# A four-layer graph network on one core: weight preparation moved into the steps of the neighbour codes, adjacency loaded during the first layer

**Profiler page.** How to read it: one execution, slowest core, us unless ns; L and a number is a source line. 1 busy time by engine, 2 the same in 40 slices (tenths; PEclk the granted TensorE clock), 3 DMA queues, 4 the chain that set the end, 5 groups by cost and what they waited for, 6 DMA issues and landing times.

```text
span 1468.4 us, 31914 instructions
## 1 busy us (share of the span) xinstructions
PE 1365.9 (93%) x13438; PEld 914.5 (62%) x13438; DVE 1119.7 (76%) x1933; ACT 732.8 (50%) x664; POOL 15.5 (1%) x30
## 2 busy tenths in 40 slices
PE   6997767899999999999999999899999999999996
PEld 4544556544444444444344444349999999999996
DVE  6619767799523333888577777679999999999996
ACT  5645878522100000222011111298999999999960
POOL 0010000000000000000000000001000000000000
PEclk9998898899999999999999999999999999999998
DMA  4577999366330001222122333564042140340210
GB/s 129 176 230 235 318 300 282 92 151 153 93 108 29 29 29 29 44 51 53 52 74 79 86 93 107 166 196 147 2 100 57 45 100 21 81 100 16 48 40 20
DMA packets 207270, 152.76 MB, mean 104 GB/s; under 512 B 174714, under 2 KB 174952, under 8 KB 202022
## 3 DMA queue, kind: packets, MB, share of 16 engines
q1 hardware_dynamic: 206874, 149.08, 36.9%
q10 hardware_dynamic: 288, 2.10, 0.3%
HBM read 91.77 MB, written 34.05 MB: 86 GB/s over the span
## 4 chain that ended last, share of the span: by engine, by line
PE 79%; DVE 10%; DMA 7%; issue 2%; ACT 1%; SPq 0%; POOL 0%; DVEq 0%; ACTq 0%; POOLq 0%
PE PS L1485 27%; PE PS L608 27%; PE PS L521 17%; DMA arena<-arena 5%; PE PS L637 2%; DVE rows L1235 2%; PE PS L1398 1%; PE PS L1434 1%; DVE arena L1317 1%; PE PS L482 1%; ACT small L980 1%; PE PS L1449 1%; DVE neigh_code L1066 1%; PE PS L1453 1%; DMA wh_rows<-rows 0%
## 5 line engine op out<-in xcount | busy, mean ns | idle before, releaser
L1485 PE MATMUL PS<-arena,rows 128*128 128x130 f16 x7744 | 448.5, 221 | 15.1 <-DVE rows L1235 15.0
L1485 PEld LDWEIGHTS PS<-arena,rows 128*128 128x128 fp8e5 x7744 | 446.9, 98 | 16.9 <-DVE rows L1235 16.4
L1028 ACT ACTIVATE rows<-arena,small 128x2708 int8<-128x2708 f32 x176 | 432.3, 2539 | 11.8 <-DMA arena<-f_rows 7.4
L608 PE MATMUL PS<-rows,arena 128*128 128x512 f16 x1806 | 394.3, 380 | 5.4 <-DVE rows L370 3.4
L608 PEld LDWEIGHTS PS<-rows,arena 128*128 128x128 bf16 x1806 | 175.6, 98 | 216.2 <-DVE rows L370 3.9
L521 PE MATMUL PS<-arena 128*128 128x512 f16 x1320 | 290.5, 380 | 6.4 <-DMA arena<-arena 6.4
L521 PEld LDWEIGHTS PS<-arena 128*128 128x128 f16 x1320 | 128.3, 98 | 159.4 <-issue 8.2
L422 ACT ACTIVATE small<-small 128x1 f32<-128x1 f32 x88 | 17.6, 200 | 364.0 <-DVE small L319 364.0
L534 DVE TENSOR_SCALAR arena<-neigh_code 128x2816 bf16 (+1 forms) x44 | 71.2, 1618 | 124.8 <-PE PS L608 124.8
L1235 DVE SCALAR_TENSOR_TENSOR rows<-rows,small,neigh_code 128x677 int32<-128x677 int32 x176 | 154.2, 918 | 3.4 <-PE PS L1485 2.5
L1238 DVE SCALAR_TENSOR_TENSOR rows<-rows,neigh_code 128x677 int32<-128x677 int32 x176 | 139.8, 857 | 1.9 <-PE PS L1485 1.9
(11 more groups left out here) (175 smaller groups left out, 1090.4 us busy)
## 6 DMA issues: line engine op xcount, KB each, us to landing
rows<-in_adj SPq DMA_DIRECT2D x21, 1354.0 KB, 7.7
arena<-f_rows SPq DMA_DIRECT2D x8, 1408.0 KB, 9.4
self_rows<-arena SPq DMA_DIRECT2D x22, 256.0 KB, 3.1
arena<-self_rows SPq DMA_DIRECT2D x22, 256.0 KB, 2.6
x_rows<-rows SPq DMA_DIRECT2D x22, 256.0 KB, 2.1
h_rows<-arena SPq DMA_DIRECT2D x22, 256.0 KB, 2.0
arena<-h_rows SPq DMA_DIRECT2D x22, 256.0 KB, 2.9
arena<-x_rows SPq DMA_DIRECT2D x8, 704.0 KB, 8.1
```

What stands on the lines that cost most here:

```text
L608: ins = pe.matmul(PS[:, 6 + s, :], blk[:, s, j, :], Y[:, j, part, :], start=j == 0 and part == 0, stop=j == NT - 1)
L1028: act.activation(signs[:, s % SRING, 0:N], frow[h % 2][:, 0:N], ACT.Sign, bias=nf2[:, h, j:j + 1], scale=-1.0).then_inc(S("l_sign"), 1)
L1485: ins = pe.matmul(PS[:, b, c:c + 2 * OC], near8[:, unit(h, part, j) % RING, i * P:(i + 1) * P], piece[:, j].rearrange("p s c -> p (s c)"), ...
```

**Starting point.**

- time, median of 3: 1472.44 us (1466.55 to 1473.01)
- profiled execution: 1470.53 us, span 1468.4 us
- TensorE busy: 1365.9 us (93%)
- VectorE busy: 1119.7 us (76%)
- ScalarE busy: 732.8 us (50%)
- chain that ended last: PE 79%, DVE 10%, DMA 7%
- page's slices of 36.7 us: the 3rd to the 8th show TensorE below nine tenths

**Reference program.**

```python
h = relu(layernorm(x)); s = where(rowsum(adj) > 0, adj @ h[:, 0], 0)
x = x + relu(h @ w_self.T + s[:, None] * w_neigh.sum(1)[None])
h = relu(layernorm(x)); agg = (mask @ h) / maximum(deg, 1)        # mask = adj > 0
x = x + relu(concat([h @ W_self + b_self, agg @ W_nb + b_nb]) @ W_comb + b_comb)
h = relu(layernorm(x)); keep = mask & (cumsum(mask, 1) <= 64)
xj = leaky_relu(keep @ h / maximum(cnt, 1) @ W_nb2.T + b_nb2)
x = x + leaky_relu(h @ W_line2.T + b_line2) + where(cnt > 0, xj, 0)
h = relu(layernorm(x)); Wh = einsum(h, W3); f1, f2 = Wh . a1, Wh . a2
x = x + elu(softmax(where(mask, leaky_relu(f1 + f2), -9e15)) @ Wh)      # 8 heads of 64
```

**Patch.**

- The adjacency tiles 0, 1 and 2 and the weights that are needed early are loaded between the x tiles of the first layer.
- Before the codes only two matrices (W_line2 and W_nb2) are transposed and split, quarter by quarter straight from PSUM, and W_self is transposed. The two weight products, the bias rows, the transposes of W_nb and the sum row of w_neigh run inside steps 0 to 12 of the codes, in PSUM banks 4 and 5. Their scratch lies in code columns that are written from step 6 or 14 on.
- The running counts use banks 0 to 3, two at a time by turns, instead of banks 0 to 5; their last group stands behind the counts of the next tile. The row sums run two steps ahead in steps 0 to 12 instead of three.
- The halves for the second layer are made in place (`Wt`), no longer stored and loaded.
- w3, a1 and a2 are loaded and the f1/f2 weights made in the first steps of the second layer's aggregation.

```diff
-        raw = [carve(Xf, 8192 * k, [KT, D], f32) for k in range(4)] + [carve(Z, 0, [KT, D], f32)]
-        a12 = carve(Z, 8192, [2, D], f32)
+        raw0 = carve(Xf, 0, [KT, D], f32)
+        raw24 = carve(Z, 8192, [KT, D], f32)
         w3_in = carve(Z, 16384, [KT, D], f32)
-        wn_in = carve(Z, 24576, [KT, D], f32)
-        wc = carve(Vf, 0, [2, KT, D], f32)
-        wT = carve(Vf, 16384, [2, KT, D], f32)
-        wP = carve(Vf, 32768, [KT, D], f32)
-        parts = [carve(Vf, 40960 + 8192 * k, [2, KT, D], f16) for k in range(2)]
-        bcols = carve(Vf, 57344, [KT, P], f32)
-        rcols = carve(Vf, 59392, [KT, P], f32)
-        bcol = carve(Vf, 61440, [2, KT], f32)
-        rsum4 = carve(Vf, 61472, [KT], f32)
-        fw32 = carve(Vf, 61488, [KT, 2 * H], f32)
-        fw_tmp = rcols.rearrange("p a b -> p (a b)")
+        a12 = carve(Z, 24576, [2, D], f32)
+        parts5 = carve(Z, 24576, [2, KT, D], f16)
+        wn_in = carve(Xf, 33792, [KT, D], f32)
+        Vw = Vf.rearrange("p (r c) -> p r c", c=NP // 4)
+        raw1, wc0 = Vw[:, 0:8, 192:448], Vw[:, 8:16, 192:448]
+        wT, wc1 = Vw[:, 0:8, 448:704], Vw[:, 8:16, 448:704]
+        raw3 = wT
+        bcols, rcols = Vw[:, 16:18, 448:704], Vw[:, 18:20, 448:704]
+        bcol = carve(SMALL, 1732, [2, KT], f32)
+        rsum4 = carve(SMALL, 1764, [KT], f32)
+        fw32 = carve(SMALL, 1780, [KT, 2 * H], f32)
...
+        ORDER = [4, 5, 1, 3]
+        MATS = {2: [4, 5], 3: [2]}
 
         def parts_of(m):
 
-            return Wt[:, 0] if m == 0 else parts[m % 2]
+            return Wt[:, 1] if m == 3 else parts5 if m == 5 else Wt[:, 0]
...
+            if l == 1:
+                pe.wait_ge(S("w_lo"), 4 * KT)
+            if l == 2:
+                pe.wait_ge(S("wt"), loaded(2))
...
+                if t == 7:
+                    load_rows(raw3, w_line2, "raw3")
+                if t == 8:
+                    sp.dma_start(raw24, w_nb2.rearrange(by_rows, p=P)).then_inc(S("raw4"), 16)
+                if t == 9:
+                    load_rows(raw1, w_self1, "raw1")
+                if t == 10:
+                    load_rows(wc0, w_comb[0:D, :], "wc0")
+                if t == 11:
+                    load_rows(wc1, w_comb[D:2 * D, :], "wc1")
+                if t == 12:
+                    with nc.allow_non_contiguous_dma(reason="biases as columns"):
+                        sp.dma_start(bcol[:, 0, :], b_self1.rearrange("(t p) -> p t", p=P)).then_inc(S("bcol"), 16)
+                        sp.dma_start(bcol[:, 1, :], b_nb1.rearrange("(t p) -> p t", p=P)).then_inc(S("bcol"), 16)
+                    sp.dma_start(wn_in, w_neigh0.rearrange(by_rows, p=P)).then_inc(S("wn"), 16)
+                    sp.dma_start(biasB[:, :], b_comb.partition_broadcast(P)).then_inc(S("biasB"), 16)
+                if t == 14:
+                    load_adj(0)
+                if t == 16:
+                    sp.wait_ge(S("w_tr"), KT)
+                    load_adj(1)
+                if t == 18:
+                    load_adj(2)
...
+            sp.wait_ge(S("h0_sb"), 1)
+            sp.dma_start(h0_row[:, :], h0T[0:NT, :]).then_inc(S("h0_dram"), 16)
+            sp.wait_ge(S("h0_dram"), 16)
+            sp.wait_ge(S("rcols"), 1)
+            sp.dma_start(h0_all[:, :], h0_row.rearrange("a b -> (a b)")[0:N].partition_broadcast(P)).then_inc(S("h0_all"), 16)
+            store_weights(4, "w_lo", KT)
+            sp.wait_ge(S("w_ps"), 2 * KT)
+            sp.dma_start(raw24, w_nb1.rearrange(by_rows, p=P)).then_inc(S("raw2"), 16)
+            store_weights(5, "w_lo", 2 * KT)
             load_adj(3)
-            sp.wait_ge(S("fw32"), 1)
-            sp.wait_ge(S("rcols"), 1)
-            sp.wait_ge(S("w_tr"), 5 * KT)
+            turn_masks(2)
+            load_adj(4)
+            load_adj(5)
...
-            load_weights(2)
+            load_own(0, 0)
+            load_own(1, 1)
+            for k in range(KT):
+                sp.dma_start(w3_in[:, k, :].rearrange("p (h o) -> p h o", o=O),
+                             w3[:, k * P:(k + 1) * P, :].rearrange("h p o -> p h o")).then_inc(S("w3"), 16)
+            sp.dma_start(a12[:, 0, :], a1.rearrange("h o -> (h o)").partition_broadcast(P)).then_inc(S("a12"), 16)
+            sp.dma_start(a12[:, 1, :], a2.rearrange("h o -> (h o)").partition_broadcast(P)).then_inc(S("a12"), 16)
             sp.dma_start(biasA[:, :], b_line2.partition_broadcast(P)).then_inc(S("bias2"), 16)
             sp.dma_start(biasC[:, :], b_nb2.partition_broadcast(P)).then_inc(S("bias2"), 16)
-            pipeline(sp, [(0, load_own)])
+            for t in range(2, NT):
+                load_own(t, t % 2)
+                if t == 5:
+                    store_weights(2, "w3_lo", 1)
+                    sp.wait_ge(S("w_out0"), 32)
+                    load_weights(2)
...
+            def high(n):
+
+                m, k = ORDER[n // KT], n % KT
+                act.wait_ge(S("w_ps"), high_item(n) + 1)
+                if n == 2 * KT:
+                    act.wait_ge(S("w_out0"), 16)
+                act.activation(parts_of(m)[:, 0, k, :], weight_bank(high_item(n)), ACT.Copy, scale=W_SCALE)\
+                   .then_inc(S("w_hi"), 1)
+
+            def keep_turned(i, k):
+
+                act.wait_ge(S("w_ps"), i + 1)
+                act.activation(row512(wT, k), weight_bank(i).rearrange("p (a b) -> p a b", a=2), ACT.Copy)\
+                   .then_inc(S("w_ev"), 1)
+
+            def weight_act(u):
+                if u < 4:
+                    high(8 + u)
+                elif u in (5, 6):
+                    for k in (2 * (u - 5), 2 * (u - 5) + 1):
+                        keep_turned(17 + k, k)
+                elif 7 <= u < 11:
+                    high(12 + u - 7)
+                elif u == 12:
+                    act.wait_ge(S("w_ps"), 27)
+                    act.activation(biasA[:, :], weight_bank(26), ACT.Copy).then_inc(S("wsum"), 1)
...
-            def code_out(t, s):
-                if t == 0:
-
-                    act.wait_ge(S("w_out0"), 32)
-                    act.wait_ge(S("w_out1"), 48)
-                    act.wait_ge(S("fw_lo"), 1)
-                    act.wait_ge(S("bias1"), 1)
-                for g in range(3):
-                    n = min(8, NT - 8 * g)
-                    if t == NT - 1 and g == 1:
-                        project_act(act, 1, "first high")
-                    act.wait_ge(S("b_cum"), 3 * t + g + 1)
-                    act.activation(V[:, 8 * g:8 * g + n, t * P:(t + 1) * P],
-                                   PSf[:, 2 * g * D:2 * g * D + n * P].rearrange("p (a b) -> p a b", b=P),
-                                   ACT.Relu, scale=-1.0).then_inc(S("b_code"), 1)
-                    if t == NT - 2 and g == 1:
-                        project_act(act, 1, "first deviation")
-            pipeline(act, [(0, code_out), (3, row_sum)], until=NT)
+            def code_out(t, g):
+                n, m = 3 * t + g, min(8, NT - 8 * g)
+                if g == 0 and t == 6:
+                    act.wait_ge(S("w_ps"), 17)
+                if g == 0 and t == 14:
+                    act.wait_ge(S("w_ps"), 27)
+                act.wait_ge(S("b_cum"), n + 1)
+                act.activation(V[:, 8 * g:8 * g + m, t * P:(t + 1) * P],
+                               PSf[:, 2 * (n % 2) * D:2 * (n % 2) * D + m * P].rearrange("p (a b) -> p a b", b=P),
+                               ACT.Relu, scale=-1.0).then_inc(S("b_code"), 1)
+
+            for n in range(2 * KT):
+                high(n)
+            row_sum(0, 0)
+            for k in range(KT):
+                keep_turned(8 + k, k)
+            row_sum(1, 1)
+            for u in range(NT):
+                code_out(u, 0)
+                if u == NT - 1:
+                    project_act(act, 1, "first high")
+                code_out(u, 1)
+                if u == NT - 2:
+                    project_act(act, 1, "first deviation")
+                if u < 13:
+                    row_sum(u + 2, u % 2)
+                    weight_act(u)
+                code_out(u, 2)
+                if u == 13:
+                    row_sum(u + 2, u % 2)
+                if 13 <= u < NT - 3:
+                    row_sum(u + 3, u % 2)
             act.wait_ge(S("iso_ps"), 1)
             act.activation(iso_row[0:NT, :], PS[0:NT, 7, 0:P], ACT.Copy, scale=3.0).then_inc(S("iso_row"), 1)
 
             project_act(act, 1)
+            act.wait_ge(S("w3"), 16 * KT)
...
+            def weight_dve(u):
+                if u < 4:
+                    low(8 + u)
+                elif u == 4:
+                    dve.wait_ge(S("biasB"), 16)
+                    add_bias(16)
+                    bias_columns(1)
+                elif 7 <= u < 11:
+                    low(12 + u - 7)
+                elif u == 11:
+                    add_bias(25)
...
-            dve.wait_ge(S("w_lo"), 3)
+            make_mask(0, 0)
+            dve.wait_ge(S("p_tr"), NT)
+            make_mask(1, 1)
```

(187 more changed lines are left out.)

164 lines of the change are left out of this document (45 added, 119 removed).

**Estimate beforehand.** Preparation was taken to hold back the codes, and TensorE to set the heavy steps after the change. 1472 - 26 (codes end earlier) + 3 = 1449 us, with some mask waits hidden 1447 us; range 1431 to 1463 us.

**After the run.** Run time went down by 1.7%.

| | before | after |
|---|---|---|
| time, median | 1471.95 us (4 runs, 1466.55 to 1473.01) | 1445.96 us (4 runs, 1444.52 to 1450.23) |
| span of the profiled execution | 1468.4 us | 1443.6 us |
| last matmul of the first layer starts | 82.2 us | 85.9 us |
| first running count (step 0) | 143.5 us | 100.2 us |
| last running count (step 21) | 277.9 us | 251.5 us |

The kernel became faster by 26.0 us: ratio 0.9829, 95% interval 0.9808 to 0.985. The starts in the table are the first and last starts of the matmul lines in the two traces.

A forecast was written before the change was run, and what follows sets the result against it.

The forecast's parts named there:

- The start of the codes: Between first layer and neighbour codes: first running count moves from 162 us to near 102 us, 60 us removed.
- The pace before: Code steps of the kernel before: 22 steps from 162 us end near 280 us, about 5.35 us each.
- the way from the end of the first layer: Ahead of the codes after the change: eight transposed quarters, one transposed matrix and h0 through DRAM take 18 to 20 us.
- the last 2 us of the forecast: In the code steps: some of the 32.5 us of mask waits hides behind heavier steps, taking 1449 to 1447 us.
- The stage after: Code steps after: ten at 8.2 us (82 us), twelve at 5.6 to 6 us (70 us), ending at 254 us.
- The f1/f2 weights: Second layer's aggregation, where VectorE now makes them: waiting for w3 may cost 0 to 5 us once.
- The first layer: First layer: weight and adjacency loads between the x tiles may cost it 0 to 3 us.
- The way to the other side: Code steps: two-bank running counts and in-order handovers stretch every step to 9 us; codes end at 300 us, time 1492 us.

**Why the prediction was right in its sum and wrong in two of its terms.**

**Main cause.** The neighbour codes are made in 22 steps, one for each tile of 128 nodes. In each step TensorE counts the tile's mask, which a DMA has transposed, and then forms running counts, which ScalarE turns into codes. The kernel became faster by 26.0 us because this stage starts earlier by more than it grew longer: most of the preparation that stood ahead of it now lies in its steps, in the first layer or in the second layer. The first running count starts at 100.2 us instead of 143.5 us, 43.3 us earlier. The codes then take 16.9 us longer (151.3 instead of 134.4 us from the first to the last running count), because the moved TensorE work now lies in their steps. The net, 43.3 - 16.9 = 26.4 us, is the gain. The stage grew by less than the work that came into it, since the steps before left TensorE idle: it did 34.2 us more work in the stage, and 17.4 us of that went into time that had been idle. Before, it waited 32.5 us for transposed masks while the DMA engines were full (share 1.04 from 180 to 260 us); after, it waited 5.1 us for masks, 5.8 us for ScalarE and 4.0 us for VectorE.

The gain has several parts. With the weight pieces put back in one piece ahead of the first step, 11.9 us of it were lost; with the first three adjacency tiles loaded late, 8.0 us; with the f1/f2 weights (those of the last layer's attention terms) made early, 2.9 us, which the noise does not tell from nothing. With all three undone the kernel took 1481.2 us and nothing of the gain was left. That loss of 33.4 us is more than the three single ones together (22.8 us), so the three are what the gain needs, but their single costs do not add up to it. A part of the excess comes from how the undone parts meet: a store of weight halves went out 20 us later than in the kernel after, and TensorE stood still for 12.6 us behind it and the f1/f2 work. The other parts of the change (halves made in place, running counts with two pairs of banks, row sums only two steps ahead) were never undone. Whether they do anything for the time stays open. TensorE's idle time in the stage was 32.6 us before, 28.1 us with all three undone, 24.9 us with the weight pieces ahead and 15.2 us after the change. So putting the pieces into the steps accounts for 9.7 of the 17.4 us, and the rest of the fall is not explained by it.

**The start of the codes, wrong.** The prediction took 162 us for the first running count of the kernel before, and hence 60 us as removed. 162.05 us is the first piece of that line in the chain of waits, and the chain shows a piece of an engine only where the end of the kernel hung on it. That piece belongs to step 2. TensorE's timeline of the kernel before shows tile counts and running counts earlier:

```profile
138.22 2.53 PE L1434 MATMUL PS<-arena,small 128*128 128x128 fp8e5 x22 [5.99 <-ACT arena L967]
...
141.17 1.94 PE L1434 MATMUL PS<-arena,small 128*128 128x128 fp8e5 x22
...
143.50 0.38 PE L1449 MATMUL PS<-arena,small 128*128 128x512 fp8e5 x1
...
150.94 2.53 PE L1434 MATMUL PS<-arena,small 128*128 128x128 fp8e5 x22 [4.86 <-DMA arena<-arena]
```

L1434 is the line of the tile counts, L1449 that of the running counts. The term was 43 us, not 60.

**The pace before, wrong by the same reading.** 22 steps from 162 to 280 us gave 5.35 us each; from 143.5 to 277.9 us they took 6.1 us each, held by transposes. The stage therefore grew by 16.9 us, where the prediction let it grow by 34 us (118 to 152 us). The prediction compared a start that was too late with an end that was right (it put it near 280 us), so the two errors are one and the same and cancel in the end of the codes. That is the main reason why 1447 us was so near to 1445.96 us: the sum rested on the end of the codes in either kernel, and only its split was wrong. A part is luck: both ends were put 2 us or more too late, and by nearly the same amount. The start of the codes after the change came near 102 us with two errors that offset each other: the way from the end of the first layer took 14 us instead of the estimated 18 to 20, while that layer ended 3.7 us later. And the last 2 us of the forecast, taken off for mask waits behind the heavier steps, were worked out from no number; no run measures them apart.

**The stage after, right in its pace, with two errors that cancel.** Predicted were a start at 102 us, ten heavy steps (with a product quarter or a bias row) of 8.2 us, 82 us in all, twelve light ones of 5.6 to 6 us, 70 us in all, and an end at 254 us. Measured were 100.2 us, heavy steps of 7.89 us, light ones of 5.1 us where no mask was waited for, and 251.5 us for the last running count. The first two heavy steps took 22.2 us instead of 16.4 us, so the heavy ones made 86 us and the light ones 65 us: 4 us more and 5 us less than forecast. That TensorE sets the pace of the heavy steps is shown: with each product's matmuls issued twice they went from 7.89 to 11.32 us and the kernel lost 22.7 of its 26.0 us. Step 1 came 11.8 us after step 0: VectorE, which has to hand over its carry, stood behind the mask of adjacency tile 3, whose load began only at 100.05 us, behind a weight load and a store, and took 9.49 us. Step 2 came 10.4 us after step 1, in part because TensorE ran at a lower granted clock after that wait.

**The f1/f2 weights, right.** 0 to 5 us were allowed for. They are now made during the second layer's aggregation. VectorE waited 10.4 us there for their factors a1 and a2, and TensorE stood still once, for 1.7 us, that it had not before. The lead of 27.0 us at its start (402.8 against 375.8 us) became 24.8 us at the end. The row of these waits in the kernel after (total us, times, longest):

```profile
DVE small L1230 <- DMA arena<-in_L_gnn_a: 10.4, 1, 10.4
```

**The first layer, a little over the range.** 0 to 3 us were allowed for the loads of weights and adjacency between the tiles of x; the layer's last matmul starts 3.7 us later (82.2 to 85.9 us). With the adjacency tiles loaded late it started at 84.2 us, so 1.7 us of it are theirs. From 20 to 50 us the DMA engines were full (1.02) and TensorE was busy for 27.17 us, where it had been busy for all 30.

**The way to the other side, taken only a little.** It was feared that hand-overs between three engines with fewer banks for the running counts would stretch every step to 9 us and the time to 1492 us. TensorE waited 5.8 us in all for ScalarE to free banks, in ten places of at most 1.0 us, where it had waited for none before. That is a cost, but a light step took 5.1 us and not 9.

**A rival.** The granted clock of TensorE rose too (0.975 to 0.983 of full speed over the span), so faster matmuls could be thought the cause. They are not: the same number of matmuls was busy for 1365.9 us before and 1363.1 us after, so by an estimate from these two numbers at most some 3 of the 26.0 us are theirs.

**What to carry to other kernels.**

Where a serial stretch of TensorE work stands ahead of a loop that leaves TensorE idle, pieces of it put into the steps cost only what goes beyond the steps' idle time; here 38.6 us ahead of the loop became 23.8 us within it. Count the pieces against each step's idle time first: as soon as a step has no gap left, every further piece is paid in full (3.43 of 3.43 us here). Undo the parts of a change one by one and also together: here they cost 22.8 us one by one and 33.4 us together. And take the first start of a stage from the engine's timeline or from the line's first start, never from the first time that its line appears in the chain of waits.

**What the runs showed of the hardware that was not expected.**

TensorE's granted clock rose with the change, without anything being aimed at it: in the stage of the codes it was 0.89 of full speed as a mean in the kernel before, where TensorE stood still again and again for masks, and 0.97 after. In the steps with weight pieces, from 120 to 200 us, it was 1.00, the level of 2.4 GHz. After the idle of 4 us ahead of step 1 in the kernel after, the granted clock from 112 to 120 us was 0.65, a mix of that level and the one of 1.2 GHz, and the same product quarter took 4.55 us that takes 3.49 us at full clock:

```profile
115.63 4.55 PE PS L1489 x8
...
124.58 3.49 PE PS L1489 x8
```

So this gap cost more than its length, and filling it would give back more than the filled time. Over the whole kernel that is little, as TensorE's busy times show (2.8 us).

A float32 matmul of 128x512 took 3.49 / 4 = 0.87 us, a float16 one of the same shape in the first layer 2.59 / 12 = 0.216 us (x12 in the chain), which is 4.0 times less. The Trainium skill says on its page "FP8 and Floating Point Precision", section "TensorE Precision Notes", that true float32 makes four passes through the array. By that rule, the trace agrees. It is this price that makes the ten weight pieces, 35 us of TensorE time, the largest thing that there is to place.
